# Row scores in two visits per step, one column score in four tiles, maxima turned on VectorE

**Profiler page.** How to read it: one execution, slowest core, us unless ns; L and a number is a source line. 1 busy time by engine, 2 the same in 40 slices (tenths; PEclk the granted TensorE clock), 3 DMA queues, 4 the chain that set the end, 5 groups by cost and what they waited for, 6 DMA issues and landing times.

```text
span 299.8 us, 8585 instructions
## 1 busy us (share of the span) xinstructions
PE 293.3 (98%) x3605; PEld 140.3 (47%) x3605; DVE 199.8 (67%) x398; ACT 177.9 (59%) x301; POOL 103.4 (34%) x144
## 2 busy tenths in 40 slices
PE   8999999999999999998999999999999999999995
PEld 3997444445544444433444444444444444444342
DVE  4778996544456656678787687867886878731134
ACT  1558968975433332585786568656865686556510
POOL 6220015767344444422442324322441244223110
PEclk9999999999999999999999999999999999999999
DMA  7980003456000000002121221222112210110103
GB/s 221 374 295 2 0 2 123 152 174 202 0 2 2 0 3 5 0 4 73 58 56 39 75 73 34 60 61 75 58 37 58 73 57 22 40 38 1 37 35 140
DMA packets 22295, 20.71 MB, mean 69 GB/s; under 512 B 6128, under 2 KB 19184, under 8 KB 22256
## 3 DMA queue, kind: packets, MB, share of 16 engines
q1 hardware_dynamic: 21392, 19.60, 20.9%
q10 hardware_dynamic: 864, 0.56, 0.6%
HBM read 15.69 MB, written 4.46 MB: 67 GB/s over the span
## 4 chain that ended last, share of the span: by engine, by line
PE 94%; DVE 2%; ACT 1%; issue 1%
PE ps L972 26%; PE ps L1067 12%; PE ps L1004 12%; PE ps L1078 12%; PE ps L1094 9%; PE ps L1039 5%; PE ps L880 5%; PE ps L890 5%; PE ps L1031 3%; PE ps L864 2%; DVE negm L765 2%; PE ps L872 1%; ACT mgu L583 1%; PE ps L1051 1%; PE ps L987 1%
## 5 line engine op out<-in xcount | busy, mean ns | idle before, releaser
L765 DVE TENSOR_REDUCE negm<-ps 128x2 f32<-128x512 f32 (+7 forms) x128 | 89.0, 743 | 9.5 <-PE ps L1039 9.4
L972 PE MATMUL ps<-xhl,mgu 128*128 128x512 f16 (+1 forms) x352 | 78.2, 379 | 0.0
L583 ACT ACTIVATE mgu<-ps,escale 128x512 f32<-128x512 f32 x80 | 53.0, 687 | 28.5 <-PE ps L1067 28.3
L583 ACT ACTIVATE early<-ps,escale 128x512 f32<-128x512 f32 x80 | 52.9, 686 | 25.7 <-PE ps L1067 25.5
L1067 PE MATMUL ps<-raw,kstack 66*128 66x512 f16 x160 | 60.4, 383 | 1.0 <-DVE mrows L783 0.4
L972 PEld LDWEIGHTS ps<-xhl,mgu 128*128 128x128 f16 (+1 forms) x352 | 34.2, 100 | 39.5 <-issue 1.5
L1004 PE MATMUL ps<-mdT,hbuf 128*128 128x512 f16 (+1 forms) x176 | 51.8, 379 | 0.0
L399 POOL TENSOR_SCALAR_AFFINE_SELECT mgu<-mgu 128x512 f32<-128x512 f32 x32 | 20.4, 637 | 56.0 <-ACT mgu L583 55.8
L379 POOL TENSOR_TENSOR hbuf<-hid,hbuf 128x512 f16<-128x512 f32 (+1 forms) x22 | 25.7, 1170 | 39.0 <-ACT hbuf L538 39.0
L399 POOL TENSOR_SCALAR_AFFINE_SELECT early<-early 128x512 f32<-128x512 f32 x32 | 20.3, 638 | 48.4 <-ACT early L583 48.2
L732 DVE SCALAR_TENSOR_TENSOR gated<-ps,sig 128x512 f32<-128x512 f32 (+1 forms) x22 | 15.2, 691 | 27.3 <-ACT sig L531 27.2
(11 more groups left out here) (114 smaller groups left out, 301.0 us busy)
## 6 DMA issues: line engine op xcount, KB each, us to landing
raw<-q_parts SPq DMA_DIRECT2D x128, 64.0 KB, 2.4
q_parts<-hbuf SPq DMA_DIRECT2D x8, 256.0 KB, 2.4
out<-x_sb SPq DMA_DIRECT2D x8, 256.0 KB, 2.1
early<-wqT SPq DMA_DIRECT2D x4, 256.0 KB, 6.9
x_sb<-x SPq DMA_DIRECT2D x2, 512.0 KB, 9.2
wo_sb<-woT SPq DMA_DIRECT2D x1, 1024.0 KB, 12.9
raw<-wg SPq DMA_DIRECT2D x1, 680.0 KB, 8.3
raw<-wu SPq DMA_DIRECT2D x1, 680.0 KB, 8.0
```

The costliest lines, as they stand in the source:

```text
L583: nc.scalar.activation(dst, ps[:, 4 + s % 2, :].rearrange("p (h q) -> p h q", h=GH), ACT.Exp, scale=escale[:, 0:1]).then_inc(exp_ready, 1)
L765: last = nc.vector.tensor_reduce(negm[:, g % 2, 2 * a:2 * a + 2], ps[:, bank:bank + 2, col:col + keys], axis=AX.X, op=ALU.max, negate=True)
L972: last = nc.tensor.matmul(ps[0:rows, bank, :], w[:, c, m * P:m * P + rows], xh[:, c, t], start=c == 0 and h == 0, stop=c == DC - 1 and h == 1)
```

**Starting point.**

- median of three runs: 301.61 us
- profiled execution, its own time: 301.53 us
- span of the profile: 299.8 us
- TensorE busy: 293.3 us (98%)
- VectorE busy: 199.8 us (67%)
- ScalarE busy: 177.9 us (59%)
- GpSimd busy: 103.4 us (34%)
- granted clock of TensorE: 1.0
- chain that ended last, by engine: PE 94%, DVE 2%, ACT 1%, issue 1%

**Computes.**

```python
# per layer, x: (2, 512, 512); H = 32 heads of 16, one key/value head
xn = layernorm(x)
q = (xn @ wq.T + bq).reshape(b, t, 32, 16)
k1, v1 = xn @ wk.T + bk, xn @ wv.T + bv
scores = einsum('bqhd,bkd->bhqk', q, k1) / sqrt(16.0)
weights = softmax(where(causal, scores, -inf))
attn = einsum('bhqk,bkd->bqhd', weights, v1).reshape(b, t, 512)
y_attn = attn @ wo.T + bo
# octonion linear layers with ternary weights, hidden width 1360
h = silu(oct_linear(xn, w_gate)) * oct_linear(xn, w_up)
y_ffn = oct_linear(h, w_down)
out = x + y_attn + y_ffn
```

**Patch.** The units of row scores are regrouped and visited in two slots of a step (3 and 7) instead of three (0, 3 and 6); in the early stage three visits per group stay. The smallest unit now lies in one PSUM bank, bank 6, which it shares with the sums. The turning of the maxima moves from a TensorE transpose with a VectorE copy to a VectorE transpose, right after the split. In slot 4 the column score is made as four products of 32 columns each, and it stands between the two halves of the weighted sums. The places of the down products shift; output products begin in step 11 (the twelfth), and the last ones of the first batch end in step 15. The elementwise work on the last hidden tile moves from step 0 to step 2. The diff leaves out the new shape of `mrows` and the renamed semaphore.

```diff
--- before.py
+++ after.py
 NQ = T // QB
-UNITS = [(0, ((3, 0), (2, 8 * QB))), (0, ((4, 0), (1, 10 * QB))), (2, ((6, 0), (0, 14 * QB))), (0, ((7, 0),)), (2, ((5, 0),))]
+UNITS = [(0, ((7, 0),)), (2, ((6, 0), (0, 14 * QB))), (0, ((5, 0), (1, 12 * QB))), (2, ((4, 0), (2, 10 * QB))), (6, ((3, 0),))]
 NU = len(UNITS)
-FREE = [-1, 1, 0, 2, 3]
-VISITS = [(0,), (1, 2), (3, 4)]
-TURN_BANKS = [7] + [4] * (NG - 1)
-VISIT_AT = [{0: 0, 3: 1, 6: 2}] * NG
+LONE = NU - 1
+FREE = [-2, -1, 1, 2]
+VISITS = [(0, 1), (2, 3, 4)]
+EARLY_VISITS = [(0, 1), (2, 3), (4,)]
+VISIT_AT = [{3: 0, 7: 1}] * NG
...
 MDT_AT = {6: (0, 3), 7: (3, 6), 8: (6, 9), 9: (9, MF)}
-ROWS_AT = {10 + 2 * (len(VISITS) * g + v): (g, v) for g in range(EARLY) for v in range(len(VISITS))}
-MAXIMA_EARLY = {17: 0}
+ROWS_AT = {10 + 2 * (len(EARLY_VISITS) * g + v): (g, v) for g in range(EARLY) for v in range(len(EARLY_VISITS))}
...
 EXPANDED_AT = {1: (2, 0), 2: (2, 1), 3: (3, 0), 4: (3, 1)}
-FIRST_AT = [(0, 1), (0, 1), (0, 2), (0, 4), (0, 5), (0, 7), (0, 8), (0, 9), (1, 1), (1, 2), (1, 4)]
-EVEN_AT = [(0, 4), (0, 5), (0, 7), (0, 8), (0, 9), (1, 0), (1, 1), (1, 2), (1, 4), (1, 5), (1, 5)]
-ODD_AT = [(1, 7), (1, 8), (1, 9), (2, 1), (2, 2), (2, 4), (2, 5), (2, 7), (2, 8), (2, 9), (3, 2)]
+FIRST_AT = [(0, 1), (0, 1), (0, 2), (0, 4), (0, 5), (0, 6), (0, 8), (0, 9), (1, 0), (1, 1), (1, 2)]
+EVEN_AT = [(-1, 8), (-1, 9), (0, 1), (0, 2), (0, 4), (0, 5), (0, 6), (0, 8), (0, 9), (1, 1), (1, 2)]
+ODD_AT = [(1, 4), (1, 5), (1, 6), (1, 8), (1, 9), (2, 0), (2, 1), (2, 2), (2, 4), (2, 5), (2, 6)]
 DOWN_AT = {}
...
 DOWN_STEPS = 3 * NT // 2
-DOWN_ADDED = {3 * j + a: (2 * j + b - 1, n) for j in range(NT // 2) for a, b, n in ((1, 1, 2), (3, 2, 0))}
-MAXIMA_AT = 3
+DOWN_ADDED = {3 * j + a: (2 * j + b - 1, n) for j in range(NT // 2) for a, b, n in ((1, 1, 0), (2, 2, 1))}
...
 SUMS_AT = 3
+SUM_PARTS = ((0, 1), (2, 3))
+COLUMN_TILES = 4
 SUMS_BANK = 6
 OUT_BANK = 7
-OUT_AT = {k: [(s, k - DOWN_STEPS, c) for c, s in enumerate((4, 7, 9) if k < NG - 2 else (4, 6, 8)) if k - DOWN_STEPS < TT]
-             + [(1, k - DOWN_STEPS - 1, DC - 1) for _ in range(k > DOWN_STEPS)] for k in range(DOWN_STEPS, NG + 1)}
+OUT_AT = {11: [(8, 0, 0), (9, 0, 1)], 12: [(1, 0, 2), (2, 0, 3), (5, 1, 0), (8, 1, 1)],
+          13: [(1, 1, 2), (2, 1, 3), (5, 2, 0), (8, 2, 1)], 14: [(1, 2, 2), (2, 2, 3), (4, 3, 0), (8, 3, 1)],
+          15: [(1, 3, 2), (2, 3, 3)]}
 LATE_AT = {NG - 2: [(2, 4, 0), (5, 5, 0), (7, 6, 0), (9, 7, 0)],
...
             def load_maxima(g):
-                sp.wait_ge(mt_read, g + 1)
-                sp.dma_start(m_dram[g].rearrange("h r (s q) -> (r s) h q", q=QB),
-                             mrows[:, g % 2, :].rearrange("s (h q) -> s h q", h=GH)).then_inc(mrow_st[g % 2], 16)
+                sp.wait_ge(mrows_ready, g + 1)
+                sp.dma_start(m_dram[g].rearrange("h r (s q) -> (h r s) q", q=QB), mrows[:, g % 2, :]).then_inc(mrow_st[g % 2], 16)
                 sp.wait_ge(mrow_st[g % 2], 16 * (g // 2 + 1))
...
                             pool.wait_ge(q_out[u], 16)
-                    hidden_low(m, b, P if m < MF - 1 else FL)
+                    if B * m + b < B * MF - 1:
+                        hidden_low(m, b, P if m < MF - 1 else FL)
                 if 2 <= m < NT + 2:
...
                     zero_above(k, DIAG[3])
+                if k == 2:
+                    hidden_low(MF - 1, B - 1, FL)
...
             for k in range(NG):
                 for s in range(NBLK):
                     exponent(k, s)
-                    if k == 0 and s == 5:
+                    if k == 2 and s == 3:
                         hidden_high(MF - 1, B - 1, FL)
...
             def maxima(g, n):
...
                 first, blocks = UNITS[n]
-                bank = 4 * (g < EARLY) + first
+                bank = (4 + first % 6) if g < EARLY else first
                 for a, col in blocks:
                     keys = 2 * QB * (a + 1)
-                    last = nc.vector.tensor_reduce(negm[:, g % 2, 2 * a:2 * a + 2], ps[:, bank:bank + 2, col:col + keys],
-                                                   axis=AX.X, op=ALU.max, negate=True)
+                    if n == LONE:
+                        src = ps[:, bank, 0:2 * keys].rearrange("p (o c) -> p o c", o=2)
+                    else:
+                        src = ps[:, bank:bank + 2, col:col + keys]
+                    last = nc.vector.tensor_reduce(negm[:, g % 2, 2 * a:2 * a + 2], src, axis=AX.X, op=ALU.max, negate=True)
                 last.then_inc(rows_used, 1)
...
             def split_maxima(g):
...
                 if g >= 2:
-                    dve.wait_ge(mt_ready, g - 1)
+                    dve.wait_ge(mrows_ready, g - 1)
                 flat = negm[:, g % 2]
...
-            def copy_maxima(g):
-                dve.wait_ge(mt_ready, g + 1)
+            def turn_maxima(g):
+                dve.wait_ge(mparts_ready, g + 1)
                 if g >= 2:
                     dve.wait_ge(mrow_st[g % 2], 16 * (g // 2))
-                nc.vector.tensor_copy(mrows[:, g % 2, :], ps[0:2 * NQ, TURN_BANKS[g], 0:P // 2].bitcast(FP16)).then_inc(mt_read, 1)
+                nc.vector.transpose(mrows[:, g % 2, :], mparts[:, g % 2].rearrange("p a s -> p (a s)")).then_inc(mrows_ready, 1)
...
             def turn_sums(g):
...
                         g, v = ROWS_AT[B * m + b]
-                        for n in VISITS[v]:
+                        for n in EARLY_VISITS[v]:
                             maxima(g, n)
-                        if v == len(VISITS) - 1:
+                        if v == len(EARLY_VISITS) - 1:
                             split_maxima(g)
-                    if B * m + b in MAXIMA_EARLY:
-                        copy_maxima(MAXIMA_EARLY[B * m + b])
+                            turn_maxima(g)
...
             for k in range(NG + 1):
                 rows, down_added = k + EARLY < NG, DOWN_ADDED.get(k)
+                if down_added and down_added[1] == 0:
+                    add_down(down_added[0])
+                if DOWN_STEPS <= k < DOWN_STEPS + TT:
+                    add_output(k - DOWN_STEPS)
                 if rows:
                     maxima(k + EARLY, 0)
-                if down_added and down_added[1] == 0:
-                    add_down(down_added[0])
-                if k > DOWN_STEPS:
-                    add_output(k - DOWN_STEPS - 1)
-                if k + 1 < NG:
-                    copy_maxima(k + 1)
-                if rows:
                     maxima(k + EARLY, 1)
-                    maxima(k + EARLY, 2)
                 if k:
...
                 if rows:
+                    maxima(k + EARLY, 2)
                     maxima(k + EARLY, 3)
-                    maxima(k + EARLY, 4)
-                if rows:
+                    maxima(k + EARLY, LONE)
                     split_maxima(k + EARLY)
+                    turn_maxima(k + EARLY)
                 if k and k % 2 == 0:
...
                 if g == EARLY and n == 0:
-                    pe.wait_ge(hid_ready, B * MF - 1)
-                if g == EARLY and n == 2:
-                    pe.wait_ge(hid_ready, B * MF)
+                    pe.wait_ge(hid_ready, 2 * MF)
                 if n == 0:
                     pe.wait_ge(stack_ld[g % 2], 16 * COPIES * len(PAIRS) * (g // 2 + 1))
-                if NU * g + FREE[n] > 0:
+                if n == LONE and g < EARLY:
+                    pe.wait_ge(rows_used, NU * g + 3)
+                elif n == LONE and g > EARLY:
+                    pe.wait_ge(turned_ready, g - EARLY)
+                elif n == 0 and g == 1:
+                    pe.wait_ge(rows_used, NU)
+                elif n < LONE and NU * g + FREE[n] > 0:
                     pe.wait_ge(rows_used, NU * g + FREE[n])
-                if g == 1 and n == 2:
-                    pe.wait_ge(mt_read, 1)
                 first, blocks = UNITS[n]
-                bank = 4 * (g < EARLY) + first
+                bank = (4 + first % 6) if g < EARLY else first
+                lone = n == LONE
                 for a, col in blocks:
...
                         for odd in range(2):
-                            half_rows = slice(odd * BANDS, (odd + 1) * BANDS)
-                            nc.tensor.matmul(ps[h * QB:(h + 1) * QB, bank + odd, end - (2 - odd) * QB:end], pick[half_rows, :],
-                                             maskq[half_rows, 0:(2 - odd) * QB], start=col == 0, stop=False, skip_group_check=True)
+                            tile = 0 if lone else odd
+                            half_rows = slice(tile * BANDS, (tile + 1) * BANDS)
+                            right = end + (odd * end if lone else 0)
+                            nc.tensor.matmul(ps[h * QB:(h + 1) * QB, bank + tile, right - (2 - odd) * QB:right], pick[half_rows, :],
+                                             maskq[half_rows, 0:(2 - odd) * QB], start=col == 0 and not (lone and odd), stop=False,
+                                             skip_group_check=True)
```

(60 more changed lines are left out.)

**Outcome.** The edit hardly moved the run time (-0.39%).

The changed kernel takes 300.75 us (median of 6 runs, 300.36 to 301.23), beside 301.87 us for the kernel before: a ratio of 0.9961 (95% interval 0.9950 to 0.9972), or 1.2 us less (0.8 to 1.5). The span of the profile goes from 299.8 to 298.5 us at the same granted clock of 1.0; VectorE's busy time grows from 199.8 to 205.6 us.

The account below looks back on a forecast made before the run. TensorE was taken to bound the kernel, by the time between its products. Terms -3.1 - 0.6 - 0.8 + 1.6 + 1.2 + 1.1 = -0.6 us gave 301.0 us, range 298.8 to 303.0.

Parts of the forecast that it names:

- One visit fewer saves about 0.22 us, 3.1 us in fourteen steps: Row-score visits on TensorE: each costs about 0.22 us beyond its columns; one fewer in fourteen steps gives -3.1 us.
- The transposes taken from TensorE save 0.04 us each, 0.6 in all: Turning the maxima on VectorE takes a transpose from TensorE, an estimated 0.04 us each: -0.6 us.
- 0.8 us in the early stage: Early stage: last reduction, awaited 0.8 us by TensorE, then 0.4 for turned maxima, shrinks to the small unit: -0.8 us.
- Stalls on the exponents in two steps of three instead of one, 1.2 us: First slot holding nothing more: two column scores stall some 0.25 us, in two of three steps instead of one: +1.2 us.
- The small unit at half the tiles, 0.1 us each: Small unit in one bank uses four tiles, not eight; its 224 columns take twice as long, 0.1 us per group: +1.6 us.
- The fifth column score in four tiles costs nothing: The fifth column score should overlap in its four tiles as the sums' products do and cost nothing.
- 1.1 us lost at the end: Kernel's end: two output products bridging the last exponent and masking become one, two earlier slots lose a filler: +1.1 us.
- The strongest counter-case: One visit fewer, ScalarE falls behind every step; TensorE stalls 0.4 us, ending about 303.5 us; slower overall given 0.25.

**Why the prediction was right, and where its steps were not.**

The forecast was 301.0 us, 0.6 us faster than 301.6, with faster as the likelier side; measured were 300.75 us, 1.2 us (0.4%) faster. The side and the range held, but the sum came about through errors on both sides, and that it lies within 0.25 us of the measured time is luck in part.

**Main cause of the outcome.** The kernel is faster because TensorE no longer stands in the first two steps after the gate and up stage. Counted from the starts of the column scores, with the same products in each stage, steps 0 to 2 got 2.5 us cheaper; the nine steps after them gained 0.4 us together and the end of the kernel, from step 12 on, lost 1.7 us. Three waits make up 2.0 of the 2.5 us. The largest was one of 0.9 us in step 1: GpSimd's held-up maskings ran back to back, a two-input instruction on VectorE, 128x16, took 1.73 us beside them, and the row scores waited for the next reduction. Moving only the last hidden tile's elementwise work in the kernel before removed it (the slot from 4.29 to 3.38 us, the kernel from 301.78 to 301.02 us, ratio 0.9970 against 0.9961 for the whole change). The changed kernel doesn't depend on that move, though: with it undone there the kernel took 300.73 us, because in the new order VectorE reaches that instruction 0.06 us after the last masking has ended. So the move alone removes this wait, and so does the rest of the change without it. Another 0.6 us, in step 0, was TensorE waiting in the chain of its own transpose and VectorE's copy; moving only the transpose to VectorE took it out (slot from 1.69 to 1.07 us), but that kernel as a whole gained 0.12%, since VectorE's transpose now stood before the reductions that the next row scores wait for (0.07 to 0.20 us in steps 1, 3, 5, 9 and 11). The third wait, 0.3 us in the slot of step 0 that held the third row visit, was one for VectorE's reductions of the visit before: the unit started 0.05 us after they ended. That the changed kernel lacks it is seen in its slots, but no run isolates what removed it, nor the last 0.5 us.

**One visit fewer saves about 0.22 us, 3.1 us in fourteen steps.** Right in kind, and near in size. With the small unit in a visit of its own again each of the first twelve steps was about 0.257 us longer, 3.1 us together; in the last two steps with row scores the third visit cost nothing together, as it filled stalls, and the kernel took 2.4 us more than the changed one (303.10 for 300.75). Making only the fifth column score full-sized within the sums, which adds nothing but two changes of tile shape, cost 0.24 us a step. So the price of a visit is, in size, that of changing tile shape in and out.

**The transposes taken from TensorE save 0.04 us each, 0.6 in all.** Mis-sized, and worked out from no row: with the transpose moved alone, a plain step's slot was 0.02 us shorter, 0.3 us in all.

**0.8 us in the early stage.** This step failed. From its first product to the first column score the gate and up stage, which holds the early row scores, takes 82.94 us before and 82.91 after, so next to nothing was gained there. The two listed waits that I put there, for a reduction and for the turned maxima, stand at 138.15 us (0.83, in step 1) and 130.49 us (0.40, in step 0), and they are the visible part of the 2.5 us above. I took a row of totals without asking when the waits fell or what had made VectorE late.

**Stalls on the exponents in two steps of three instead of one, 1.2 us.** Nearly right in size: in steps 3 to 11 there are six of 0.29 us against three of 0.26, 1.0 us more. Before the change this stall stood in a step's second slot, not in its first, as I had it: it was the second that held a column score alone.

**The small unit at half the tiles, 0.1 us each:** no run isolates it; it took 0.225 us as part of the visit. Between the two ends nearly all that the spared visit brings is used up: three plain steps with equal work (3 to 5) take 29.33 us in both kernels. The terms don't quite account for it. In step 2, which has no such stall in either kernel, the changed one is 0.11 us shorter (9.42 us, one down pair taken off, for 9.52), where 0.257 and 0.02 saved and an estimated 0.1 given back leave 0.18; the rest has no experiment.

**The fifth column score in four tiles costs nothing.** Right: the sums go on 0.22 us after its start, as after a full one.

**1.1 us lost at the end.** Right in kind, too small: 1.7 us. The wait of 0.79 us before the last sums is there, and slot 8 of step 15 takes 443 ns where its column score alone takes 218. Left out were the empty first slots of steps 13 and 14, 941 ns where the column score alone takes 218: 0.7 us each, partly offset by stalls that the old order had there. A row visit in the slot before them brought those slots down to 469 and 467 ns. The new places of the output products cause the wait before the last sums, but going back doesn't help: with the old places alone put back, in the changed kernel, that wait was gone and the steps from 15 on won 1.0 us, while the steps before lost 2.6, and the kernel took 303.44 us. In its profile the stretch from the first column score to the last product grew by 1.6 us, to 170.58; the time before that stretch was 0.6 us longer, and four of the six executions had a granted clock of 0.993 to 0.994, so its median overstates what the places cost.

The strongest counter-case, stalls of 0.4 us in every step, didn't occur: two steps of three have 0.29. Its price was also too low: 0.4 us in sixteen steps are 6.4 us, 3.7 more than the 0.25 us in two steps of three that were counted, which ends near 304.7 us and not at 303.5.

**What to carry to other kernels.**

Ask when a listed wait falls, and what made its releaser late, before a total is credited to a stage: here a wait of TensorE on VectorE went back to GpSimd, and to a copy on ScalarE before that. Look at the granted clock of every execution before two medians are compared. Where two buffers alternate between a producer and a consumer, add two neighbouring slots and compare the sum with the latency from the start of a product to the freeing of its buffer; filler moved out of one slot has to be made up in its neighbour. Work added outside the short pair only moves such a stall (by one slot, from 0.29 us to 0.29 us), and work added inside it shortens the stall (from 941 to 469 ns). A gain of grouping shapes is real and measurable, but each regrouping redraws where the fillers stand, so the ledger has to be made stage by stage.

**What the runs showed of the hardware.**

- VectorE's 128x16 instruction with two SBUF inputs took 1.73 us (1.72 in the kernel with the transpose moved) beside back-to-back GpSimd maskings, and 0.17 to 0.18 with none running. It ended within 0.03 us of the end of the last masking, so it stood through the two maskings that followed as well, and not only through the one in progress. A 128x16 instruction with one SBUF input took 0.50 to 0.61 us beside such maskings and 0.17 otherwise.
- Two changes of tile shape on TensorE, 128x32 to 128x128 and back, cost 0.24 us; a visit of 64x32 tiles between full-tile products cost 0.257 us beyond its work. Four 66x32 products of 512 columns in four column tiles took the time of one 66x128 product, 0.22 us.
- A VectorE transpose of 128x32 float16 took 0.21 us, as much as the PSUM copy that it replaced.
